# A graph attention layer on eight cores: own q through the bank of turned blocks, constants in two transfers, new engine orders, and 20 matmuls of zeros at the start

## The edit

Four things are changed together.

1. The table of constants `cf` is reordered: its small columns come first and go in one transfer, the identity and the two triangles and segment tables go in a second one, queued behind the first adjacency chunk and ahead of W. `turn_w` and `decode(0)` wait for the second.
2. TensorE starts with 20 matmuls of a zeroed tile, 128x128 by 128x512 bf16, into a bank of `v_ps`; nobody reads them.
3. The own q products 2 to 5 are written to `t_ps`, the bank of turned blocks, in place of `v_ps`. Users of `t_ps` now wait for the one before them through a list `freed`. `project(0)` waits for two saved q in place of six.
4. The lists of calls of TensorE, VectorE, ScalarE and GpSimd are laid anew, and VectorE converts 11 chunks in place of 12. The list of TensorE from the 30th projection on, VectorE's last part, and the start of each are shown; the middle parts are changed in the same manner.

```diff
-DVE_CHUNKS = [3, 12, 14, 15, 18, 22, 23, 24, 27, 28, 31, 33]
+DVE_CHUNKS = [4, 12, 16, 18, 20, 23, 24, 26, 28, 31, 33]
...
+        def q_ps(i):
+
+            return v_ps[:, i, :] if i < KD else t_ps
...
-            sp.dma_start(cf_sb[:, :], cf).then_inc(consts_in, 16)
+            sp.dma_start(cf_sb[:, 0:C_ID], cf[:, 0:C_ID]).then_inc(consts_in, 16)
             sp.dma_start(wordc_sb, wordc).then_inc(consts_in, 16)
             load_chunk(0)
+            sp.dma_start(cf_sb[:, C_ID:C_F], cf[:, C_ID:C_F]).then_inc(tables_in, 16)
             sp.dma_start(w_sb, w.rearrange("(k p) o -> p k o", p=P)).then_inc(w_in, 16)
...
             dve.memset(flags[:, :, :], 0.0)
+            dve.memset(idle[:, :], 0.0).then_inc(idle_ready, 1)
...
+            def turning(saved, count):
+
+                if freed:
+                    pe.wait_ge(*freed[-1])
+                freed.append((saved, count))
+
...
             def turn(p):
                 j = 2 * p
-                wait(pe, mixT_saved, turned_mixed[0])
-                wait(pe, gT_saved, p)
-                wait(pe, first_saved, 1 + GROUPS // 2 if p == 0 else 0)
+                turning(gT_saved, p + 1)
...
-                wait(pe, q_saved, 6 if p == 0 else 0)
+                wait(pe, q_saved, KD if p == 0 else 0)
...
+            def keep_going(count):
+
+                for _ in range(count):
+                    pe.matmul(v_ps[:, 3, :], idle[:, 0:P], idle[:, :], start=True, stop=True)
...
+            pe.wait_ge(idle_ready, 1)
+            keep_going(20)
             pe.wait_ge(consts_in, CONSTS)
             pe.wait_ge(consts_ready, 1)
             open_words(0)
+            pack(0)
             turn_w()
-            pack(0)
             square_w(0)
+            turn_x(0)
             open_words(1)
             square_w(1)
-            turn_x(0)
+            turn_x(1)
             own_q(0)
+            prefix(0)
+            own_q(1)
             pack(1)
```

More of the change, by code:

```diff
@@ L78 @@
 TOP_CODE = LEAST_CODE + N - 1
[L80 to L85, removed]
+C_SEGL = 0
 C_EDGE = C_SEGL + 32
@@ L97 @@
 C_BOUND = C_EPS_SIM + 1
-C_F = C_BOUND + 4 * TILES
+C_ID = C_BOUND + 4 * TILES
+C_TRI = C_ID + P
+C_TRIQ = C_TRI + P
+C_SEGH = C_TRIQ + P
+C_SEGV = C_SEGH + HUBW
+C_F = C_SEGV + CANDS[HEAVY]
 IN_GAT = NB // HUB_BLOCKS * HUB_BLOCKS
@@ L172, in build @@
         ones3 = sb("ones3", [3, P], BF16)
+        idle = sb("idle", [P, 512], BF16)
         packw = sb("packw", [P, 2, G], BF16)
@@ L270, in build @@
         consts_in = sem("consts_in")
+        tables_in = sem("tables_in")
         w_in = sem("w_in")
@@ L509, in _ @@
             clear(0)
+            clear(1)
+            clear(2)
             own_norms(0)
-            clear(1)
-            for i in range(0, 8):
+            gather(0)
+            gather(1)
+            clear(3)
+            for i in range(2, 6):
                 gather(i)
             own_norms(1)
[L515 to L521, removed]
-            clear(4)
-            gather(13)
-            gather(14)
-            col_norms(0)
[L526 to L531, removed]
-            col_norms(1)
[L533 to L539, removed]
+            gather(6)
+            clear(4)
+            for i in range(7, 11):
+                gather(i)
+            clear(5)
+            for i in range(11, 19):
+                gather(i)
+            col_norms(0)
+            clear(6)
+            for i in range(19, 23):
+                gather(i)
+            move_q(3)
+            gather(23)
+            gather(24)
+            own_norms(2)
+            gather(25)
+            clear(7)
+            col_norms(1)
+            gather(26)
+            gather(27)
+            gather(28)
+            clear(8)
+            gather(29)
             move_q(4)
+            gather(30)
+            gather(31)
             col_norms(2)
[L542 to L545, removed]
             gather(32)
             gather(33)
+            gather(34)
             move_q(5)
+            gather(35)
+            col_norms(3)
+            col_norms(4)
             move_q(6)
[L550 to L555, removed]
+            gather(36)
+            gather(37)
             move_q(7)
+            gather(38)
+            gather(39)
+            col_norms(5)
             rstd_of(0)
-            normalise(0)
-            col_norms(5)
-            rstd_of(1)
+            move_q(8)
             col_norms(6)
@@ L631, in decode @@
                 c, b = CANDS[t], ONES[t]
+                wait(dve, tables_in, 16 if t == 0 else 0)
                 seg = cf_sb[:, C_SEGH:C_SEGH + c] if t == 0 else cf_sb[:, C_SEGV:C_SEGV + c] if t == HEAVY else cf_sb[:, C_SEGL:C_SEGL + c]
@@ L853, in _ @@
             decode(0)
-            save_x(0)
             keep(0)
             own_products(0)
-            convert(3)
+            save_x(1)
             own_sums(0)
-            save_x(2)
+            convert(4)
             lane_norms(0)
+            select(0)
             words_of(1)
-            select(0)
+            lane_norms(1)
             decode(1)
             indices(0)
-            lane_norms(1)
             keep(1)
             select(1)
+            own_products(1)
             indices(1)
-            own_products(1)
             words_of(2)
@@ L875, in _ @@
             select(2)
-            own_products(2)
[L877 to L883, removed]
+            convert(12)
+            indices(2)
+            words_of(3)
+            products(0)
+            decode(3)
+            own_products(2)
             products(1)
-            products(2)
             keep(3)
             select(3)
-            convert(15)
+            convert(16)
+            words_of(4)
             indices(3)
-            words_of(4)
+            products(2)
+            decode(4)
+            own_sums(2)
             products(3)
+            keep(4)
+            select(4)
             similarities(0)
-            spread(0)
[L894 to L901, removed]
+            products(4)
+            convert(18)
+            indices(4)
+            convert(20)
+            products(5)
+            spread(0)
             words_of(5)
@@ L904, in _ @@
             decode(5)
+            keep(5)
             own_similarities()
+            products(7)
             lane_norms(3)
-            products(7)
-            keep(5)
             select(5)
-            spread(1)
-            convert(22)
-            products(8)
             convert(23)
             indices(5)
+            similarities(1)
             convert(24)
+            spread(1)
+            words_of(6)
+            products(8)
+            decode(6)
             products(9)
-            similarities(2)
[L918 to L927, removed]
-            products(12)
[L929 to L933, removed]
+            keep(6)
+            own_weights()
+            products(10)
+            select(6)
+            convert(26)
+            indices(6)
+            products(11)
+            mix(0)
+            similarities(2)
+            convert(28)
+            products(12)
             words_of(7)
@@ L937, in _ @@
             select(7)
-            similarities(4)
[L939 to L948, removed]
+            products(13)
+            indices(7)
+            similarities(3)
+            products(14)
+            convert(31)
+            spread(2)
+            products(15)
+            early_words()
+            similarities(4)
             convert(33)
-            products(16)
+            spread(3)
             words_of(8)
             decode(8)
+            residual(0)
             keep(8)
+            mix(1)
             select(8)
+            products(16)
+            indices(8)
             products(17)
-            indices(8)
+            spread(4)
             similarities(5)
-            similarities(6)
-            mix(3)
-            normalise(1)
+            mix(2)
+            look_over()
+            residual(1)
             products(18)
             spread(5)
+            mix(3)
             residual(2)
+            similarities(6)
             spread(6)
+            normalise(0)
+            products(19)
+            know_general()
             mix(4)
+            products(20)
+            similarities(7)
             residual(3)
-            look_over()
+            normalise(2)
+            spread(7)
+            products(21)
+            mix(5)
             residual(4)
[L969 to L975, removed]
+            similarities(8)
             mix(6)
-            products(21)
-            similarities(8)
             spread(8)
@@ L1096, in save_q @@
                 h, (first, end) = i % KD, Q_TILES[i // KD]
-                of = v_ps[:, i % 4, 0:(end - first) * P].rearrange("p (t r) -> p t r", r=P)
+                of = q_ps(i)[:, 0:(end - first) * P].rearrange("p (t r) -> p t r", r=P)
                 to = wq[:, h, q_slot(1):q_slot(2) + 1:q_slot(2), :] if i < KD else qall[:, first - 3:end - 3, h, :]
@@ L1119, in _ @@
             convert(0)
+            save_w()
```

(166 more changed lines are left out.)

115 lines of the change are left out of this document (52 added, 63 removed).

## The program it belongs to

```python
# x: (8192, 256) f32, adj: (8192, 8192) int32 with about 4 million edges at most, W: (256, 256) f32
Wh = x @ W.T
norms = norm(Wh, axis=1, keepdims=True)
sim = Wh @ Wh.T / (norms * norms.T + 1e-8)
mask = (adj > 0) | eye(N)
alpha = softmax(where(mask, sim, -inf), axis=1)
x = layernorm(x + alpha @ Wh)        # eps 1e-5, no scale or bias
```

## Baseline

| | |
|---|---|
| measured time, 3 runs | 193.76 us median (193.31 to 195.9) |
| profiled execution, its own time | 192.04 us |
| its span, slowest core (core 1) | 190.2 us |
| spans of cores 0 to 3 | 184.9, 190.2, 182.2, 189.7 us |
| spans of cores 4 to 7 | 171.6, 168.3, 171.4, 173.7 us |
| granted TensorE clock, median of die 0 and of die 1 | 0.843 and 0.877 of full speed |
| busy: PE, PE weight load, VectorE, ScalarE, GpSimd | 141.2, 100.3, 127.2, 85.8, 91.3 us |
| bytes read from HBM by this core | 40.99 MB |

### Profiler output for the unedited kernel

The page is one execution under the profiler, slowest core; times in us unless marked ns, Lnnn a source line. Parts: engine busy times, 40 slices in busy tenths (PEclk is TensorE's granted clock), DMA queues, the critical chain, the costliest instruction groups (busy, mean ns, idle before and its releaser), DMA issues.

```text
span 190.2 us, 3489 instructions; the slowest of 8 cores (168.3 to 190.2 us)
## 1 busy us (share of the span) xinstructions
PE 141.2 (74%) x1069; PEld 100.3 (53%) x1069; DVE 127.2 (67%) x510; ACT 85.8 (45%) x167; POOL 91.3 (48%) x130
## 2 busy tenths in 40 slices
PE   0298699953699966899935999299987799697510
PEld 0166485542588834756812787187665567274200
DVE  2478968551988988785406975968687688575650
ACT  0425795468053654273932356624663335153400
POOL 2300040474077478767881037807728944675110
PEclk9999958678556999659985599859999799999985
DMA  5999999999999799999999349984101200302011
GB/s 135 241 332 339 382 334 322 348 317 325 321 354 322 234 285 298 350 303 291 311 341 288 144 119 357 289 319 136 34 21 43 72 4 0 107 2 83 3 57 40
DMA packets 9791, 40.90 MB, mean 215 GB/s; under 512 B 1911, under 2 KB 4221, under 8 KB 6310
## 3 DMA queue, kind: packets, MB, share of 16 engines
q1 hardware_dynamic: 7654, 36.28, 57.4%
q0 software_dynamic: 2112, 4.34, 9.0%
HBM read 40.99 MB, written 1.05 MB: 221 GB/s over the span
## 4 chain that ended last, share of the span: by engine, by line
PE 47%; DVE 22%; DMA 8%; issue 7%; another core or an unknown queue 6%; POOL 3%; ACT 3%; SPq 0%; DVEq 0%; POOLq 0%; ACTq 0%
PE v_ps L1327 17%; PE words L1280 6%; DMA gat<-x,idx 5%; PE agg_ps L1339 4%; PE t_ps L1311 4%; PE v_ps L1404 4%; DMA adj_sb<-adj_h 3%; DVE cand L616 2%; PE agg_ps L1372 2%; DVE codes L660 2%; PE sel_ps L1292 2%; ACT mask L1057 2%; PE sel_ps L1359 2%; DVE bits L640 2%
## 5 line engine op out<-in xcount | busy, mean ns | idle before, releaser
L475 POOL DMA_INDIRECT gat<-x,idx x44 | 47.5, 1081 | 32.6 <-issue 17.1
L1327 PE MATMUL v_ps<-wq,gT 128*128 128x288 f32 x176 | 59.3, 476 | 2.1 <-ACT gT L1062 1.9
L1327 PEld LDWEIGHTS v_ps<-wq,gT 128*128 128x128 f32 x176 | 35.9, 221 | 12.0 <-ACT gT L1062 2.6
L1057 ACT ACTIVATE mask<-adj_sb,cf_sb 128x2048 bf16<-128x2048 int32 (+2 forms) x22 | 41.5, 1889 | 0.6 <-DMA adj_sb<-adj 0.6
L1067 ACT ACTIVATE v_ps<-v_ps 128x256 f32<-128x256 f32 x44 | 16.3, 370 | 29.9 <-PE v_ps L1327 27.9
L1062 ACT ACTIVATE gT<-t_ps 128x512 f32<-128x512 f32 x22 | 13.1, 594 | 23.8 <-PE t_ps L1311 20.4
L1280 PEld LDWEIGHTS words<-packw,mask 128*128 128x128 bf16 x520 | 17.8, 99 | 9.7 <-issue 5.2
L1311 PE MATMUL t_ps<-cf_sb,gat 128*128 128x128 f32 x88 | 16.3, 313 | 5.4 <-issue 3.1
L1280 PE MATMUL words<-packw,mask 128*128 128x8 bf16 x520 | 18.1, 167 | 2.4 <-ACT mask L1057 1.1
L616 DVE MAX8 cand<-words 128x8 f32<-128x128 f32 (+1 forms) x41 | 7.3, 243 | 15.5 <-remote 11.8
L1311 PEld LDWEIGHTS t_ps<-cf_sb,gat 128*128 128x128 f32 x88 | 11.8, 162 | 8.5 <-issue 4.0
(11 more groups left out here) (128 smaller groups left out, 233.5 us busy)
## 6 DMA issues: line engine op xcount, KB each, us to landing
adj_sb<-adj SPq DMA_DIRECT2D x27, 1024.0 KB
adj_sb<-adj SPq DMA_DIRECT2D x4, 896.0 KB
x_sb<-xown SPq DMA_DIRECT2D x1, 1024.0 KB, 9.3
adj_sb<-adj SPq DMA_DIRECT2D x2, 512.0 KB
out<-z SPq DMA_DIRECT2D x8, 128.0 KB
gat<-x,idx POOLq DMA_INDIRECT x44, 7.8
adj_sb<-adj_h SPq DMA_DIRECT2D x1, 512.0 KB
cf_sb<-cf SPq DMA_DIRECT2D x1, 344.0 KB
```

Source lines behind the costliest of these rows:

```text
L475: pool.indirect_dma_start(out=gat[:, j, 0:D], out_offset=None, in_=x, in_offset=bass.IndirectOffsetOnAxis(ap=idx[:, j:j + 1], axis=0), bou ...
L1057: act.activation(mask_of(n), adj_of(n), ACT.Sign, bias=cf_sb[:, C_MHALF:C_MHALF + 1]).then_inc(converted_a, 1)
L1327: at = pe.matmul(v_ps[:, j % 4, 0:D + QR].rearrange("p (i r) -> p i r", r=QR), gT[:, p % 2, b * D + h * P:b * D + (h + 1) * P], q_moving(t ...
```

## Expected

No single engine was taken to bound the kernel: the adjacency stream holds the first two thirds, then a tail. Terms 1.5 + 1.5 + 1 + 0.5 = 4.5 us off 193.8 gave 189.3 us, 8 in 10 within 180 to 197.

## On the chip

Run time went down by 7.3%.

The change takes the kernel from 194.54 to 180.12 us (medians of four runs each; the faster runs of the two compared give a ratio of 0.927, 95% interval 0.917 to 0.936): 14.4 us where 4.5 were forecast. The page of core 1 of the changed kernel, the slowest again: its span, the busy time, the granted clock and the DMA share in 40 slices.

What follows compares the result with a forecast made beforehand.

Steps and rivals of the forecast that it cites:

- the middle: VectorE stood 7.59 us before the words of a tile; moved packs and converts were expected to give back 1.5 us.
- What bounds the kernel: No single engine: the adjacency stream holds the first two thirds, then a tail of nearly 45 us on core 1.
- The start: Kernel start: earlier constants, first chunk about 1 us sooner, zeros perhaps halving the 1.11 us turning of W; together 1.5 us.
- Own q through the bank of turned blocks: First projections: own q through the other bank frees them of a wait; given nothing in the sum.
- The tail: Kernel end: last convert, started at 144.86 us, comes 3 us forward; 2.6 and 1.5 us pushed behind last pack; net gain 1 us.
- The look at the general case: At the kernel's end: this look moves off the end, a gain of 0.5 us.
- The strongest way to the other side: Mixing behind the last pack misses the gaps, moved GpSimd calls starve projections: 198 us; slower by over 2% given 0.15.

## Afterwards

### Why the prediction was wrong

The direction was right and the time of 180.1 us lies at the very edge of the range of 180 to 197, but 4.5 us were forecast and 14.4 measured. The main cause of the outcome is the order of the calls: with the new lists alone, and constants, q banks and TensorE's start as before, the kernel took 176.2 us, where the kernel before took 193.6 on that chip. The step that failed is the middle: it was given 1.5 us, for packs brought forward, and the adjacency stream was summed at nothing, as if it ran at its own rate whatever the lists do. On the slowest core the words of tile 7 came 10.2 us earlier.

- **What bounds the kernel.** I said that the adjacency stream holds the first two thirds and that no engine bounds the rest, and noted that the cores of one die end 15 us behind with the same work. I then summed the change on engine steps of the slow core and never asked what that gap was made of. Most of the gain lay in it. The ring of six buffers had no slack on the die behind: between 55 and 130 us the loads of its slowest core waited 42.9 us for converts, and those of all four cores on the other die 0 us. With the change it is 8.3 us, and the last load goes out 7.4 us earlier. The die ahead gained about 2 to 5 us (168.5 after, 170.9 to 173.6 before on four chips), close to the size forecast; the die behind, which sets the time, came from 187 to 189 us to 172. The slack alone is not all of it: with every part of the change up to some 60 us and the old lists from there on, the loads of that core waited 3.8 us for converts, and the kernel still took 185.8 us.
- **The start, 1.5 us forecast.** The small pieces came: the constants are used 2.2 us earlier, the first chunk is in 0.9 us earlier, the turning of W fell from 1.11 to 0.64 us. They are worth nothing at the end: without the zeros the kernel took 180.4 us against 180.1, and the new lists with zeros and split constants took 176.8 us, without them 176.2. TensorE's granted clock stood at its full level (2.4 GHz) in those first microseconds in both kernels, yet a first matmul group ran faster behind zeros. The Trainium skill, "TensorE: Matmul & The Clock Gate", Part 1, says that the array starts throttled and that activity releases it; by that page the zeros should speed the first matmuls, and this trace agrees in its durations, 0.64 us against 1.09 without them, though not in its granted clock; the kernel's time doesn't follow.
- **Own q through the bank of turned blocks, "I give it nothing".** Wrong by 3.3 us on the slow side: with q back in its old banks the kernel took 176.8 us. Four more products now go through a bank that the turned blocks of x need as well, each behind the save of the one before; that this chain is the cost is argued from the code, the 3.3 us are measured. I saw the wait that the move takes from the first projection and not the chain that it makes.
- **The middle, 1.5 us forecast.** I read VectorE's 7.59 us without work as a wait for packs that a better order would bring forward. The pack was already done, by its record, at 94.68 us, and VectorE went on at 101.25; such late results are only on the die behind, and the changed kernel has them too, up to 8.4 us long. What the order changed is that the ring now has the slack to live with them: on core 3 such waits sum to 21.5 us before and 21.9 after (30 to 130 us), while the loads' waits for converts fell from 44.5 us to 0.0. That the rest of the 10.2 us comes this way is argued. Moving the convert of chunk 12 alone ahead of three calls on VectorE took the kernel from 193.5 to 187.9 us; the load of chunk 18 waits for that convert.
- **The tail, 1 us forecast.** I took the convert at 144.86 us for that of the last chunk; it was that of chunk 31, and the last one started at 151.6. It moved to 136.8, by 14.8 us and not by 3. The part that the forecast meant, the calls taken from ahead of it, was 4.6 us (from the words of tile 7 to the convert 16.6 us before, 12.1 after); the other 10.2 us came from ahead of these words. The cost was sized near: 4.1 us of work behind the last pack were feared, and from the last convert to the end of the last normalisation it is 36.9 us against 32.9 before.
- **The look at the general case, 0.5 us forecast.** It took 0.44 us behind the last normalisation (184.43 to 184.87 us) and is gone from there. From the end of that normalisation to the end of the span it is now 4.0 us in place of 5.7, which is 1.2 us more than forecast; no run separates the look from the store behind it.
- **The strongest way to the other side**, 198 us with starved projections, did not come: the pushed work stood, but what lies ahead of it had been brought forward by more.

What stays open. Moving one convert gives 5.6 of the 14 us; I did not find the other calls of the start that count, and no run shows what the slack of the ring is worth by itself. Putting the last pack of tile 2 ahead of two q products gave nothing (193.8 us against 193.6). And why TensorE's results come late on one die is not explained by any view.

The Trainium skill, "PSUM — Partial Sum Buffer", section "Engine vs sequencer instructions", says that VectorE's and ScalarE's queues are strictly first in, first out. The trace agrees: on the slowest core the convert of chunk 12 stood behind products, an index list and a sum until 63.6 us. With that convert put ahead of them it began at 54.6 to 57.6 us on the cores of the die ahead, where it had begun at 58.0 to 61.4.

### What to carry to other kernels

Where cores with equal work end apart, find out what the late ones wait for before summing anything: here the gap held the largest term. In a ring of buffers, compare for each load what came last, the DMA before it or the call that frees its buffer; a stream that is bound by the DMA on one core can be bound by an engine's list on another, and in an in-order list the call that frees a buffer goes ahead of all that can wait. And undo each part of a bundled change by itself: here the lists alone were 4 us faster than the lists with the three ideas added.

### What the hardware showed

TensorE's results reach the other engines late on one die only, the one behind: in the profiled executions of all eleven kernels no core of the die ahead has such a wait between 30 and 130 us. Core 1 of the kernel before, VectorE's timeline:

```profile
93.42 0.22 DVE L757 TENSOR_REDUCE dots<-prod 128x2 f32<-128x64 f32 x1
101.25 0.89 DVE L616 MAX8 cand<-words 128x8 f32<-128x128 f32 x4 [7.61 <-remote]
```

And TensorE's, the last pack of that tile first:

```profile
94.13 0.55 PE L1280 MATMUL words<-packw,mask 128*128 128x8 bf16 x16
94.54 1.22 PE L1327 MATMUL v_ps<-wq,gT 128*128 128x288 f32 x4
98.83 1.12 PE L1311 MATMUL t_ps<-cf_sb,gat 128*128 128x128 f32 x4 [3.07 <-issue]
```

All 16 matmuls of the pack are on record by 94.68 us, VectorE waits for nothing else that the profile shows, and its wait ends 6.6 us later. Between 30 and 130 us such waits ("remote") sum on core 1 to 16.7 us before (11.8, 3.3 and 1.6) and 17.9 us after (8.3, 7.5 and 2.1), and on core 5 of the other die there are none in either. So the change did not cure them. On the other cores of core 1's die they sum to 11.7 to 21.5 us before and 4.5 to 21.9 us after. The matmuls' ends are modelled in the profile, so the records can't say whether the work or the signal was late. The granted clock does not explain which die is behind: in the profiled execution of the kernel with the one pack moved, die 1 had a clock of 0.757 against 0.848 and ended at 175.3 us, die 0 at 181.3.
